# Token lists per batch in expert regions of a list in memory, and three quarters of the expert matrices prepared in the cross stage

## The edit

The ranking of the pairs moves into the plan of the cross stage as a step "rank" for each batch. Each expert owns a region of 2048 entries of a list in memory, zeroed in the attention stage; each batch's tokens are stored into it by indirect stores of 4 bytes (two for each tile of 128 tokens), at the expert's running base. After the last batch the list is loaded as 128 rows of 128 entries, and one product with a one-hot matrix picks the 39 rows that hold tokens. The first 12 of the 16 matrix pieces are loaded, rounded on ScalarE and subtracted on GpSimd at given steps of the cross stage; the last 4 stay in the expert stage, with the subtraction on VectorE. To make room, the attention output and the mixing map keep one buffer, and x has three.

```diff
+    def high(self, act, n):
+        same = [m for m in range(n + 1) if self.slot(m) == self.slot(n)]
+        act.wait_ge(self.loaded[self.slot(n)], 16 * len(same))
+        act.activation(self.piece(self.hi, n), self.source(n), ACT.Copy).then_inc(self.hi_done, 1)
+
+    def low(self, eng, n, done):
+        eng.wait_ge(self.hi_done, n + 1)
+        eng.tensor_tensor(self.piece(self.lo, n), self.source(n), self.piece(self.hi, n).bitcast(F32), ALU.subtract).then_inc(done, 1)
...
+    def list_tile(self, pool, list_dram, tile):
+        for m in range(2):
+            pool.indirect_dma_start(out=list_dram, out_offset=bass.IndirectOffsetOnAxis(ap=self.slot_i[:, m, tile:tile + 1], axis=0),
+                                    in_=self.token[:, tile:tile + 1], in_offset=None).then_inc(self.listed, 16)
...
+    for b in range(B - 1):
+        plan += turned("x1_t", b) + turned("o_t", b + 1)
+        plan += [("rank", b - 1)] if b else []
+        plan += rows("mix", b) + turned("a_t", b + 1) + rows("o_proj", b + 1)
+        plan += turned("x2_t", b) + [("logit", b)] + energies(b + 2)
+        plan += [("logit_t", b)] if b + 2 < B else []
+    b = B - 1
+    plan += turned("x1_t", b) + [("logit_t", b - 1)] + rows("mix", b) + [("rank", b - 1)]
+    plan += turned("x2_t", b) + [("logit", b), ("logit_t", b), ("rank", b)]
...
+    pieces_at = {("o_proj", 0, 0): 0, ("o_proj", 0, 2): 1, ("mix", 0, 0): 2, ("mix", 0, 2): 3}
+    pieces_at.update({("o_proj", last, i): PIECES + i for i in range(TILES)})
+    pieces_at.update({at: 2 * PIECES + n for n, at in enumerate((("x2_t", last - 1, KC - 1), ("x1_t", last, KC - 1), ("mix", last, 0), ("mix", last, 2)))})
...
+                if step in pieces_at:
...
+                    s.low(pool, pieces_at[step], s.lo_done)
+                if kind == "rank" and b < last:
+
+                    pool.wait_ge(ranked, b + 1)
+                    for i in range(TILES):
+                        g.list_tile(pool, list_dram, TILES * b + i)
...
+                if kind == "rank":
+
+                    own = slice(TILES * b, TILES * (b + 1))
+                    dve.wait_ge(full[bank], nth + 1)
+                    link(dve.tensor_copy(tot[:], ps[bank][:, P:P + TILES * E].rearrange("p (i e) -> p e i", e=E)))
+                    link(dve.tensor_tensor_scan(run[:].rearrange("p e i -> p (e i)"), keep[:].rearrange("p e i -> p (e i)"),
+                                                tot[:].rearrange("p e i -> p (e i)"), 0.0, ALU.mult, ALU.add))
+                    link(dve.tensor_tensor(past[:], run[:], tot[:], ALU.subtract))
+                    link(dve.tensor_tensor(past[:], past[:], g.base[:].unsqueeze(2).broadcast_to([P, E, TILES]), ALU.add))
+                    link(dve.tensor_tensor(g.next[:], g.base[:], run[:, :, TILES - 1], ALU.add))
+                    link(dve.tensor_copy(g.base[:], g.next[:]))
+                    link(dve.tensor_tensor(rank[:], ps[bank][:, 0:TILES * E].rearrange("p (i e) -> p i e", e=E),
+                                           past[:].rearrange("p e i -> p i e"), ALU.add))
+                    for m in range(2):
+                        link(dve.tensor_tensor(prod[:], rank[:], g.hot[:, m, own], ALU.mult))
+                        link(dve.tensor_reduce(g.slot_f[:, m, own], prod[:], AX.X, ALU.add))
+                    dve.tensor_copy(g.slot_i[:, :, own], g.slot_f[:, :, own]).then_inc(ranked, 1)
...
-            for n in range(PIECES * KC):
-                if n >= RAW:
-                    wait_low_s(sp, n - RAW)
+            for n in range(EARLY, PIECES * KC):
+                s.load(sp, s_dram, n)
+            sp.wait_ge(g.listed, 16 * 2 * TT)
+            sp.dma_start(list_t[:], list_dram.rearrange("(c p) o -> c (p o)", p=P)).then_inc(list_in, 16)
...
+            for i in range(TILES):
+                g.list_tile(pool, list_dram, TILES * (B - 1) + i)
             pool.memset(m_half[:], -0.5).then_inc(const, 1)
-            for n in POOL_PIECES:
-                low_s(pool, n, s_lo_pool)
-            pool.wait_ge(tokens_ready, 1)
+            pool.wait_ge(const, 1)
+            pool.wait_ge(rows_ready, 2)
+            pool.wait_ge(g.x_stored, 16 * B)
...
-            for u in range(2 * TT // LIST):
-                m, own = u // (TT // LIST), slice(u * LIST % TT, u * LIST % TT + LIST)
-                if u >= 2:
-                    dve.wait_ge(list_done, u)
-                dve.tensor_tensor(lane_hot[:, u % 2], g.i128[:].unsqueeze(1).broadcast_to([P, LIST, P]),
-                                  lane[:, m, own].unsqueeze(2).broadcast_to([P, LIST, P]), ALU.is_equal).then_inc(list_ready, 1)
-                link(dve.tensor_tensor(tile_is[:], g.i128[:, 0:J + 1].unsqueeze(1).broadcast_to([P, LIST, J + 1]),
-                                       tile_f[:, m, own].unsqueeze(2).broadcast_to([P, LIST, J + 1]), ALU.is_equal))
-                dve.tensor_tensor(tile_hot[:, u % 2], tile_is[:], g.token[:, own].unsqueeze(2).broadcast_to([P, LIST, J + 1]),
-                                  ALU.mult).then_inc(list_ready, 1)
-                dve.wait_ge(list_ready, 2 * u + 3)
-                split_next()
...
+            pe.wait_ge(rows_ready, 1)
+            pe.wait_ge(list_in, 16)
+            pe.matmul(PS_Y[0][:, 0:J], list_t[:], own_row[:], start=True, stop=True).then_inc(tokens_full, 1)
+            pe.wait_ge(rows_ready, 2)
             turn(0)
-            wait_low_s(pe, PIECES * KC - 1)
+            pe.wait_ge(s.lo_done, PIECES * KC)
```

More of the change, by code:

```diff
@@ L80, in __init__ @@
         self.wx_raw = arena.at("wx_raw", [P, 2, CC, DX], F32, 4 * KB)
-        self.on_sb = [arena.at(f"on_sb{i}", [P, KC, T], F32, (8 + 8 * i) * KB) for i in range(2)]
-        self.x_sb = [arena.at(f"x_sb{i}", [P, TILES, D], F32, (24 + 8 * i) * KB) for i in range(2)]
+        self.on_sb = arena.at("on_sb", [P, KC, T], F32, 8 * KB)
+        self.x_sb = [arena.at(f"x_sb{i}", [P, TILES, D], F32, at * KB) for i, at in enumerate((24, 32, 16))]
         self.wo_raw = arena.at("wo_raw", [P, KC, D], F32, 40 * KB)
@@ L86, in __init__, with slot, rows, piece @@
         self.wx_in, self.c_in, self.wo_in, self.id_done = sem("wx_in"), sem("c_in"), sem("wo_in"), sem("id_done")
-        self.x_in = [sem(f"x_in{i}") for i in range(2)]
-        self.on_in = [sem(f"on_in{i}") for i in range(2)]
+        self.x_in = [sem(f"x_in{i}") for i in range(3)]
+        self.on_in = sem("on_in")
+S_AT = ((167, 183), (125, 141), (48, 0), (109, 77))
+RAW_AT = (40, 44, 64, 68)
+EARLY = 3 * PIECES
+class Matrices:
+    def __init__(self, nc, ctx, arena):
+        sem = lambda name: ctx.enter_context(nc.semaphore(name))
+        self.hi = [arena.at(f"s_hi{k}", [P, E, D], F32R, hi * KB) for k, (hi, lo) in enumerate(S_AT)]
+        self.lo = [arena.at(f"s_lo{k}", [P, E, D], F32R, lo * KB) for k, (hi, lo) in enumerate(S_AT)]
+        self.raw = [arena.at(f"s_raw{i}", [P, ROWS_S * E], F32, at * KB) for i, at in enumerate(RAW_AT)]
+        self.loaded = [sem(f"s_in{i}") for i in range(len(RAW_AT))]
+        self.hi_done, self.lo_done = sem("s_hi_done"), sem("s_lo_done")
+    def slot(self, n):
+        return n % 2 if n < EARLY else n - EARLY
+    def rows(self, s_dram, n):
+        of_k = s_dram[(n // PIECES) * P * D:(n // PIECES + 1) * P * D]
+        return of_k.rearrange("(p q r) e -> p q (r e)", p=P, q=PIECES)[:, n % PIECES]
+    def piece(self, part, n):
+        return part[n // PIECES][:, :, n % PIECES * ROWS_S:(n % PIECES + 1) * ROWS_S]
+    def source(self, n):
+        return self.raw[self.slot(n)][:].rearrange("p (r e) -> p e r", e=E)
+    def load(self, sp, s_dram, n):
+        sp.dma_start(self.raw[self.slot(n)][:], self.rows(s_dram, n)).then_inc(self.loaded[self.slot(n)], 16)
+    def high(self, act, n):
[5 more added lines that the diff above has]
+        eng.tensor_tensor(self.piece(self.lo, n), self.source(n), self.piece(self.hi, n).bitcast(F32), ALU.subtract).then_inc(done, 1)
 class Common:
@@ L145, in attention_plan @@
     at += [(8 * PER_BATCH * b - 33.0, "load_x", b) for b in range(1, B)]
-    at += [(104.0 + 2 * n, "ahead", n) for n in range(6)] + [(119.0, "ahead_id", 0)]
+    at += [(104.0 + 2 * n, "ahead", n) for n in range(7)] + [(119.0, "ahead_id", 0)]
     at += [(29.1, "entry_in", 0), (31.1, "entry_w", 0)]
@@ L300, in load_ahead @@
                     load_outputs(sp, ahead, o_dram, 0)
[L301 to L304, removed]
+                if n >= 4:
+                    sp.dma_start(ahead.x_sb[n - 4][:], late["x"][n - 4].rearrange("(i p) f -> p i f", p=P)).then_inc(ahead.x_in[n - 4], 16)
             def load_piece(n):
@@ L740, in cross_plan, with cross @@
     plan = energies(0) + turned("o_t", 0) + turned("a_t", 0) + energies(1) + rows("o_proj", 0)
[L741 to L748, removed]
+    for b in range(B - 1):
+        plan += turned("x1_t", b) + turned("o_t", b + 1)
+        plan += [("rank", b - 1)] if b else []
+        plan += rows("mix", b) + turned("a_t", b + 1) + rows("o_proj", b + 1)
```

(117 more changed lines are left out.)

216 lines of the change are left out of this document (103 added, 113 removed).

## The program it belongs to

```python
x = _layernorm(x + _L0_attn_ref(x, Wq, Wk, Wv, Wo))        # 32 heads of 16, window of 128
x = _layernorm(x + _L0_xattn_ref(x, ctx, Wq, bq, Wk, bk))  # x mixed by softmax(query @ key.T) of the context
x = _layernorm(x + _L0_ffn_ref(x, gate_w, W, atoms, expert_atom_weights, importance, mask_idx))

# _L0_ffn_ref, 8 experts, the best two for each token:
logits = jnp.clip(xt @ gate_w.T, -50.0, 50.0)
top_w, top_idx = jax.lax.top_k(logits, 2)
rw = jax.nn.softmax(top_w, axis=-1)
deltas = jax.nn.softmax(expert_atom_weights, axis=-1) @ atoms
weighted = deltas * jax.nn.sigmoid(importance)
vals = jnp.einsum('tk,tks->ts', rw, weighted[top_idx])
contrib = jax.ops.segment_sum((xt[:, mask_idx % H] * vals).T, mask_idx // H, num_segments=H)
out = xt @ W.T + contrib.T
```

## The kernel as it stood

| what | value |
|---|---|
| time, median of 3 runs | 905.78 us (904.65 to 905.96) |
| profiled execution, its own time | 908.95 us |
| span of the profile | 907.2 us |
| busy: TensorE, VectorE, ScalarE, GpSimd | 701.4, 547.5, 337.9, 188.9 us |
| stretch 656 to 711 us: busy TensorE, VectorE, ScalarE, GpSimd | 9.06, 49.02, 32.35, 12.80 us |
| stretch 740 to 760 us (expert loop): busy TensorE | 20.00 us |
| stretch 840 to 907 us: busy TensorE, VectorE | 4.18, 32.58 us |

### Profiler output for the unedited kernel

One profiled execution on the slowest core, in us unless ns is written; L12 is line 12 of the kernel. 1 busy time (PEld: TensorE's weight loads), 2 busy tenths in 40 slices (PEclk: granted clock), 3 DMA queues, 4 the chain that ended last, 5 costly groups with the idle time before them and its releaser, 6 DMA issues. The chain is left out here.

```text
span 907.2 us, 14129 instructions
## 1 busy us (share of the span) xinstructions
PE 701.4 (77%) x4773; PEld 530.7 (58%) x4773; DVE 547.5 (60%) x1829; ACT 337.9 (37%) x590; POOL 188.9 (21%) x185
## 2 busy tenths in 40 slices
PE   4669999989999999998758789899502599999200
PEld 3546676667666667664447677777402488888100
DVE  5467766775656765676067789796479522222364
ACT  4115444443334443355643234232165333333022
POOL 2000210020023222332130020100022322221484
PEclk9899999999989998999988899999755699999655
DMA  6876868577766667669131050201155355554476
GB/s 226 165 141 151 207 163 215 139 178 181 168 176 140 123 138 138 115 117 271 38 116 47 1 162 1 93 1 47 55 177 161 117 162 163 163 163 128 143 242 205
DMA packets 65480, 125.58 MB, mean 138 GB/s; under 512 B 14531, under 2 KB 29635, under 8 KB 62339
## 3 DMA queue, kind: packets, MB, share of 16 engines
q1 hardware_dynamic: 52819, 105.54, 42.9%
q0 software_dynamic: 10288, 18.75, 9.0%
q10 hardware_dynamic: 2304, 0.40, 0.3%
HBM read 75.93 MB, written 48.23 MB: 137 GB/s over the span
## 5 line engine op out<-in xcount | busy, mean ns | idle before, releaser
L546 DVE CUSTOM_DVE_ANT_0 masked<-ps_s,mask 128x256 bf16<-128x256 f32 (+1 forms) x512 | 172.9, 385 | 112.7 <-PE ps_s L657 112.5
L482 ACT ACTIVATE probs<-ps_e 128x512 f32<-128x512 f32 (+1 forms) x256 | 126.2, 542 | 142.5 <-PE ps_e L683 124.0
L676 PE MATMUL ps_e<-q_st,k_st 99*128 99x256 bf16 (+1 forms) x512 | 95.5, 269 | 13.7 <-DMA q_st<-m_part 8.3
L657 PE MATMUL ps_s<-k_st,q_st 96*128 96x256 bf16 (+1 forms) x512 | 89.9, 273 | 13.3 <-DMA q_st<-parts_dram 9.6
L1356 DVE TENSOR_TENSOR l_lo<-ps_x,l_hi 128x512 fp32r<-128x512 f32 x39 | 27.0, 692 | 99.1 <-ACT l_hi L1257 99.1
L417 POOL DMA_INDIRECT s_dram<-e_value,e_index x32 | 50.2, 1568 | 129.8 <-DMA s_dram<-e_value,e_index 121.4
L676 PEld LDWEIGHTS ps_e<-q_st,k_st 99*128 99x128 bf16 x512 | 47.0, 101 | 45.7 <-ACT probs L482 13.5
L657 PEld LDWEIGHTS ps_s<-k_st,q_st 96*128 96x128 bf16 x512 | 33.9, 101 | 41.3 <-issue 16.6
L1222 POOL DMA_INDIRECT xg<-x_dram,pair_token x39 | 38.8, 995 | 90.8 <-PE ps_x L1408 76.6
L719 PE MATMUL ps_o<-probs,v_sb 128*17 128x256 f32 (+1 forms) x1024 | 56.9, 364 | 0.8 <-ACT probs L482 0.8
L1245 ACT ACTIVATE s_raw<-ps_x 128x512 f32<-128x512 f32 x39 | 23.3, 597 | 85.2 <-PE ps_x L1423 85.2
(11 more groups left out here) (229 smaller groups left out, 1452.4 us busy)
## 6 DMA issues: line engine op xcount, KB each, us to landing
parts_dram<-parts SPq DMA_DIRECT2D x32, 384.0 KB, 2.6
y_dram<-s_raw SPq DMA_DIRECT2D x39, 256.0 KB, 2.0
s_dram<-x_raw SPq DMA_DIRECT2D x16, 512.0 KB, 4.6
o_dram<-o_sb SPq DMA_DIRECT2D x32, 256.0 KB, 4.6
s_raw<-s_dram SPq DMA_DIRECT2D x16, 512.0 KB, 3.9
k_st<-parts_dram SPq DMA_DIRECT2D x16, 384.0 KB, 6.3
q_st<-parts_dram SPq DMA_DIRECT2D x16, 384.0 KB, 7.8
x_raw<-in_x_t SPq DMA_DIRECT2D x4, 1024.0 KB, 12.2
```

The costliest lines, as they stand in the source:

```text
L482: act.activation(probs[:, head % SLOTS, c0:c1], ps_e[e % 2][:, 0:c1 - c0], ACT.Exp).then_inc(exp_done, 1)
L546: last = dve.tensor_tensor_reduce(out=masked[:, s % 2, n * width:(n + 1) * width], in0=ps_s[s % 3][:, n * width:(n + 1) * width], in1=mask ...
L657: mm = pe.matmul(ps[:, n * width:(n + 1) * width], q_st[0:ROWS, r % STACKS, h, i * P:(i + 1) * P], k_st[0:ROWS, r % STACKS, h, (i + 1) * P ...
L676: mm = pe.matmul(ps_e[e % 2][:, c0:c0 + width], k_st[0:MROWS, r % STACKS, h, j * P:(j + 1) * P], q_st[0:MROWS, r % STACKS, h, j * P:j * P ...
```

## Expected

VectorE was taken to bound the kernel between the cross stage's end and the first turned token tile. From 905.8 us, 32 us saved there and 8 us added in the cross stage gave 882 us, range 868 to 896.

## Measured

New time over old: 1.0228, so slower.

The changed kernel took 929.29 us (median, 922.96 to 929.58) beside 905.87 us before: ratio 1.0228, 95% interval 1.0164 to 1.0291. It is slower, by 23.4 us by the medians (20.7 us by the ratio), where 24 us less were forecast. The profiled execution after has a span of 927.6 us, 20.4 us more than before. A table of starts in both timelines says where they come in.

The account below looks back on a forecast made before the run.

Parts of the forecast that it names:

- 5 us for landing of the last store, loading the list and the block change: Between cross stage and first turned token tile: these three estimated together at 5 us, by a load's 3.93 us.
- The rest of that sum: Same stretch: ranking at most 5.5 us, eight stores 10, product and copy 1, first gather 1.3 to issue, 5.0 to land.
- 32 us were forecast: Saving between the cross stage's end and the first turned token tile: 60.6 - 28 = 32 us.
- the 60.6 us: Length before the change of VectorE's chain from the cross stage's end to the first turned token tile, 655.82 to 716.43.
- the sum of 28 us: What was to be left of that stretch after the change, along the list's path from batch 3's ranking to the first gather.
- 8 us for the cross stage: Cross stage: share of 31 us of VectorE stalls plus some 12 us of ranking that was expected to show.
- VectorE stands while GpSimd divides: Cross stage: each of twelve GpSimd divisions takes 2.55 us from VectorE, 31 us in all.
- the slack would hide most of it: Cross stage: divisions placed mainly in projections and mixes, where VectorE has slack, so most is hidden and 8 us show.
- The strongest way to slower: Cross stage: VectorE has no slack, all 31 us plus some 9 us show, giving 914 us; chance of slower 0.08.

## Review

### Why the prediction was wrong

The forecast was 882 us; the kernel took 929.29 us, 1.0228 (1.0164 to 1.0291) times the kernel before.

- **The main cause.** The token lists are written by indirect stores of 128 entries of 4 bytes, and the tokens of one expert are neighbours in memory, 4 bytes apart. Such stores land slowly. Eight of them are issued in 10 to 12 us, and the load that waits for the last was issued 16.2 us after the last issue. With the same stores spread so that neighbours lie 512 bytes apart, it followed after 1.2 us, and the kernel took 0.9895 (0.9854 to 0.9937) times the kernel before. With entries widened to 64 bytes it followed after 1.2 us too, and the ratio was 0.9876 (0.9807 to 0.9945). The layout alone is thus worth 1.0228 - 0.9895 (ratios of two jobs, each to the kernel before in it), 3.3% or 30 us, and turns a faster kernel into a slower one.
- **The term that failed: 5 us for landing of the last store, loading the list and the block change.** It was taken from the 3.93 us of one load of a matrix piece, a transfer of another kind. It measured 17.4 us for the block change (the cross stage's block did not end while stores were outstanding: 0.32 us when there were none before it) + 16.2 us for landing + 2.05 us for the load, 35.7 us in all. With the stores spread the three were 0.76 + 1.2 + 1.9 us. The kernel before has no store of 4 bytes to memory. Its nearest are 32 scatters in the attention stage that add entries of 32 bytes; they landed 3.0 to 10.6 us after the issue, 3.3 us in the median, so they would have given the same small price. A term without a row of its kind should have kept the range open.
- **The rest of that sum held.** From the last turning of logits to the first turned tile the kernel before needs 59.8 us and the changed one 60.0 us. With the stores spread it is 699.48 - 669.26 = 30.2 us, 29.6 us less than before, where 32 us were forecast. Some 3 us of the 32 were a misreading: the 60.6 us from which the sum of 28 us was taken run to the landing of the second gather, and the sum counts only the first, whose tile was turned at 713.56, 57.7 us after the same start.
- **The term that was too small: 8 us for the cross stage.** It grew by 23.2 us. Without the stores of batches 0 to 2 it grew by 11.2 us, with them spread by 19.9 us, with wide entries by 19.5 us. Each figure is from one trace. So about 11 us belong to twelve divisions, their loads, the ranking and the new order and buffers, some 9 us to having the stores in GpSimd's order (with the spread list this part holds about 1 us per batch of address arithmetic), and 3.3 us to slow landing. The 9 us arise where eight stores stand ahead of a norm's two short operations, so that the normed rows, and TensorE behind them, come late. Counted from the stage's first product, the second of these operations started at 116.2 us behind batch 0's spread stores and at 110.0 us without them, and at 163.5 against 155.0 us behind batch 1's. A kernel with the norm's operations ahead of the stores was not run.
- **That VectorE stands while GpSimd divides was half right, and so was that the slack would hide most of it.** The forecast took 2.55 us from VectorE for each of twelve divisions, 31 us, of which 8 us were to show. What showed came where a division met the row norms, which TensorE waits for: four operations of 1.92 us together took 6.24 to 7.34 us beside two divisions. But four subtractions ran beside a division in 2.48 us, their length without one, so not all of VectorE's time was taken. The forecast weighed VectorE's mean load in windows of 10 us, and not which operation the stall meets and what waits for it.
- **What was not foreseen: loads caught behind the stores.** A 512 KB piece asked for at 622.08, while stores of batch 1 were landing, took 14.4 us, and one in the expert stage 22.6 us; with the stores spread such pieces took 3.8 to 6.7 us. ScalarE waits for pieces in its fixed order, so TensorE stood 12.66 us for a rounding behind such a piece. Most of that wait was not lost in the end: with the stores spread TensorE still waits 5.27 us there and 2.3 us just behind it, and the stage is 3.3 us shorter.
- **The strongest way to slower was named for another reason.** It had all stalls of VectorE come to light (914 us). VectorE's stalls were not what made the kernel slower: without the slow landings, and with all divisions in place, it is faster than before by 1%. At 897.86 us it would still have been above the forecast range of 868 to 896 us, mainly by the cross stage.

The page "DMA: Bandwidth & Descriptors" of the Trainium skill says under "Specifications" that transfers under 512 B are done as read-modify-write. That rule of size holds for the spread list's 4-byte stores and for the neighbouring ones alike, and they landed 1.2 and 16.2 us behind the last issue, so here the place of the writes decides and the size does not. Read-modify-writes of one place that hold one another up would fit both; no run shows the mechanism itself.

### What to carry to other kernels

When a scatter writes small entries to memory, see where neighbours of one store land: keep entries apart that are written at about the same time, by wider entries (64 bytes, all written, were enough here) or by a turned index (4 bytes every 512 bytes were enough), and price such a store by its landing, which in a profile shows as a wait of whoever needs it ("issue" in the chain, a late block end, a slow load beside it). Before work is put on an engine that others depend on, look at what stands behind it in that engine's order, such as a norm's short operations, and at whose operation it will stall, and not at mean load.

### What the runs showed of the hardware

- Indirect stores of 128 x 4 bytes to neighbouring addresses held up other transfers: a load of 512 KB took 12.9 to 22.6 us beside them, 3.8 to 6.7 us beside the same stores spread by 512 bytes.
- While only such stores are outstanding, the DMA share does not show them: the mean busy share of the 16 engines read 0.01 to 0.02 at 600 to 620 us and 0.00 at 682 to 700 us. When other transfers stand beside them, it reads high at a low rate: the windows of 575 to 595 us of the kernel after, and then of the one without these stores, end in share and GB/s:

```profile
575.00:595.00 20.00, 16.45 (x89) 13.24 (x88) 17.15 (x34) 7.47 (x17) 3.62 (x3) 1.00 0.95 104
```

```profile
575.00:595.00 20.00, 17.45 (x89) 14.33 (x88) 15.67 (x29) 5.50 (x11) 3.64 (x3) 1.00 0.33 106
```

- From their first issue at 607.66 us the eight stores of batch 1 gave their last semaphore event at 636.05, 28.4 us; spread, from 606.21 to 617.31, 11.1 us, and that is all but the issue (10.1 us) itself.
- The end of a stage's block waited for GpSimd's outstanding stores, though no instruction of the kernel does: all engines started again at 700.0, while the last ranking had ended at 682.63.
- A GpSimd subtraction of 128x1024 takes 2.85 to 3.2 us in the changed kernels. VectorE's norm operations beside it come out longer by most of the time that the two share: four that take 1.92 us alone took 6.24 us, of which 5.1 us beside two subtractions. Four VectorE subtractions with one source in PSUM (tile ps_c) took 2.48 us, with a GpSimd subtraction beside them and without.
